# A state-space mixer's opening in eight steps of a pair of tiles, with its table stores issued by GpSimd

**Trace summary.** One profiled execution on the slowest core, in us unless ns is written; L12 is line 12 of the kernel. 1 busy time (PEld: TensorE's weight loads), 2 busy tenths in 40 slices (PEclk: granted clock), 3 DMA queues, 4 the chain that ended last, 5 costly groups with the idle time before them and its releaser, 6 DMA issues.

```text
span 1316.8 us, 26372 instructions
## 1 busy us (share of the span) xinstructions
PE 1116.3 (85%) x7747; PEld 886.2 (67%) x7748; DVE 984.3 (75%) x1596; ACT 568.4 (43%) x1285; POOL 304.1 (23%) x280
## 2 busy tenths in 40 slices
PE   4368995395879999999999999999999997499980
PEld 2246784384657778778777777787777784378860
DVE  5843332977678999998999999989989997534436
ACT  5511110458645454555546464645455455111110
POOL 1034553120001111111111111121111122266640
PEclk9779998697889999999999999999999998699995
DMA  9679545566683434333442423243334325885439
GB/s 357 230 299 413 168 163 165 204 115 159 206 213 91 113 95 117 106 92 95 120 106 74 125 88 114 84 117 106 99 96 120 82 82 198 311 332 165 159 122 380
DMA packets 113935, 213.33 MB, mean 162 GB/s; under 512 B 13759, under 2 KB 41003, under 8 KB 109511
## 3 DMA queue, kind: packets, MB, share of 16 engines
q1 hardware_dynamic: 96688, 150.59, 36.8%
q0 software_dynamic: 16896, 61.88, 14.4%
q10 hardware_dynamic: 278, 0.10, 0.0%
HBM read 149.60 MB, written 62.91 MB: 161 GB/s over the span
## 4 chain that ended last, share of the span: by engine, by line
PE 53%; DVE 27%; issue 10%; ACT 5%; DMA 3%; DVEq 1%; POOL 1%; SPq 0%; ACTq 0%; POOLq 0%
PE bank L530 16%; PE bank L1172 10%; PE bank L1078 10%; DVE x_c L1376 7%; PE bank L1041 3%; DVE xres L779 3%; PE bank L1105 3%; DVE wts L1398 3%; PE bank L519 2%; DVE x_c L1459 2%; DVE xres L1450 2%; PE bank L1090 2%; PE bank L1135 1%; DVE w_lo L1358 1%; DMA pair_rows<-mix_y_sb,mix_place 1%
## 5 line engine op out<-in xcount | busy, mean ns | idle before, releaser
L1078 PE MATMUL bank<-xn_hi,w_hi 128*128 128x512 f32 x512 | 207.8, 406 | 4.7 <-DVE w_lo L1358 4.7
L1078 PE MATMUL bank<-xn_lo,w_hi 128*128 128x512 f32 x512 | 201.1, 393 | 0.0
L1078 PE MATMUL bank<-xn_hi,w_lo 128*128 128x512 f32 x512 | 201.1, 393 | 0.0
L757 DVE TENSOR_TENSOR mix_y_sb<-bank,mix_eb 128x512 f32<-128x512 f32 x78 | 54.0, 692 | 171.8 <-issue 95.5
L1172 PE MATMUL bank<-wo_hi,y_both 128*128 128x512 f32 x512 | 169.0, 401 | 2.5 <-DVE y_both L1372 1.4
L1398 DVE TENSOR_TENSOR_SCAN wts<-a_flat,ident 128x512 f32<-128x512 f32 x128 | 163.2, 1276 | 4.0 <-DMA a_flat<-a_rows 4.0
L592 ACT CAST mix_xg_T_hi<-bank 128x512 fp32r<-128x512 f32 x78 | 45.8, 587 | 256.7 <-PE bank L519 256.7
L1376 DVE SCALAR_TENSOR_TENSOR x_c<-x_raw,par,x_c 128x512 f32<-128x512 f32 x192 | 143.2, 760 | 10.7 <-DVE x_c L1376 0.9
L1514 POOL TENSOR_TENSOR rs_grp<-v_grp,minus_half 128x4 f32<-128x4 f32 x32 | 58.6, 1831 | 358.8 <-DVE v_grp L1427 358.8
L1508 POOL TENSOR_TENSOR c_ring<-c_ring,e_ring 128x512 f32<-128x512 f32 x32 | 56.8, 1775 | 340.4 <-DMA e_ring<-e_rows 181.7
L1078 PEld LDWEIGHTS bank<-xn_hi,w_hi 128*128 128x128 f32 x512 | 97.0, 189 | 30.1 <-DVE w_lo L1358 5.1
(11 more groups left out here) (265 smaller groups left out, 2119.7 us busy)
## 6 DMA issues: line engine op xcount, KB each, us to landing
a_flat<-a_rows SPq DMA_DIRECT2D x128, 256.0 KB, 3.7
w_raw<-in_L_attn_W_in_dram SPq DMA_DIRECT2D x36, 256.0 KB, 3.9
mix_w_raw<-in_L_ffn_expert_w_dram SPq DMA_DIRECT2D x8, 1024.0 KB, 11.7
xn_rows<-mix_xn SPq DMA_DIRECT2D x8, 1024.0 KB, 7.6
w_parts_hi<-mix_w_hi SPq DMA_DIRECT2D x8, 1024.0 KB, 20.6
w_parts_lo<-mix_w_lo SPq DMA_DIRECT2D x8, 1024.0 KB, 22.9
mix_w_raw<-pair_rows SPq DMA_DIRECT2D x8, 1024.0 KB, 10.3
g_rows<-g_stage SPq DMA_DIRECT2D x16, 512.0 KB, 3.2
```

The costliest lines, as they stand in the source:

```text
L1078: last = nc.tensor.matmul(banks[i % 2][:], w_grp[pw][:, i, k, :], xn[px][:, k, b.tb * BLK:(b.tb + 1) * BLK], start=(k == 0 and n == 0), st ...
```

**Starting point.**

| what | value |
|---|---|
| median of 3 runs | 1319.13 us (1318.91 to 1320.59) |
| the profiled execution | 1318.82 us |
| its span | 1316.8 us, granted TensorE clock 0.928 of full speed |
| TensorE, VectorE, ScalarE, GpSimd busy | 85%, 75%, 43%, 23% of the span |
| TensorE in 345 to 360 us | busy 10.30 of 15.00 us |
| TensorE's idle time before `bank<-xn_hi,w_hi` (L1078), released by VectorE's `w_lo` (L1358), whole span | 4.7 us |
| VectorE `g_stage<-bank` (L1246), a pair at 378.23 us | 1.29 us |

**Task.**

```python
x = x + 0.5 * moe(layernorm(x))      # 8 experts, the best 2 per token
x = x + mixer(layernorm(x))
x = x + 0.5 * moe(layernorm(x))

def mixer(h):                         # 32 heads of 64, 8 groups, state of 32
    z, xBC, dt = split((h @ W_in + b_in) * mup)
    x, B, C = split(silu(causal_conv(xBC, conv_w, taps=4) + conv_b))
    dt = softplus(dt + dt_bias)
    a = exp(dt * -exp(A_log))
    s[t] = a[t] * s[t-1] + dt[t] * outer(x[t], B[t])
    y = (s @ C + D * x) * silu(z)
    y = y * rsqrt(mean(y * y in each group) + eps) * norm_w
    return y @ W_out + b_out
```

**Modification.** The opening goes pair by pair: steps 0 to 3 are the pair of groups 0 to 3 in the four quarters, steps 4 to 7 the pair of groups 4 to 7. B and C have four places instead of two: steps 2 and 3 use the buffer of the weights (`wts`), the others two pairs in a buffer of their own. The raw values of a tile have two places instead of four, and the weight tiles of the second pair are split into a buffer of W_out. TensorE projects two steps ahead of its products. The tiles of x and z of block 0 stand between the steps. The stores of g, b and C are issued by GpSimd, and the four transfers that add b_out to the residual come from the same queue behind steps 3 to 6. Before, they were issued as soon as each quarter was normalised. The turn of x waits for the last step's eviction, and the loads of block 0 wait for the first stores alone. The diff, cut; most of the removed lines, which are in the kernel before, are left out too:

```diff
...
+        def bc_slot(s, i2):
+            return (wts_pair if s in (2, 3) else bc_pair)[:, s % 2, i2, :]
+        def bc_last(s):
+            return s - 4 if s in (4, 5) else s - 2 if s >= 6 else None
+        def bc_raw_of(i2):
+            return bc_raw[:, 2 + i2, :]
+        wo_bc = [w[:, :, :].rearrange("p c d -> p (c d)").rearrange("p (i k n) -> p i k n", i=2, k=KD) for w in wo]
+        def bc_weights(part, i):
+            return w_grp[part][:, i, :, :] if i < 2 else wo_bc[part][:, i - 2, :, :]
...
+        def bc_tile(pe, s, i2):
+            j, q, m = s // NQ, s % NQ, 2 * s + i2
             if q == 0:
...
+                pe.wait_ge(bw_split, 2 * j + i2 + 1)
             pe.wait_ge(mid.xt_used, (q + 1) * QT)
...
+            if s >= BC_STEPS - 2:
+                pe.wait_ge(in_taken, 2 * (s - (BC_STEPS - 2)) + i2 + 1)
+            elif m >= 2:
                 pe.wait_ge(bc_taken, m - 1)
...
+        def bc_step(pe, s):
+            bc_tile(pe, s, 0)
+            bc_tile(pe, s, 1)
+        def bc_products(pe, s):
+            pe.wait_ge(bc_silu, 2 * s + 2)
             pe.wait_ge(mid.xt_used, NT)
...
+            if s:
+                pe.wait_ge(g_out[0], 2 * s)
+                pe.wait_ge(g_out[1], 2 * s)
+                pe.wait_ge(b_out_sb, s)
             for c in range(QT):
                 t = slice(c * P, (c + 1) * P)
                 for i in range(4):
                     rows = slice(i * NS, (i + 1) * NS)
...
+                    last = nc.tensor.matmul(banks[2 + i][:, t], bc_slot(s, 0)[rows, t], bc_slot(s, 1)[rows, t],
                                             start=True, stop=True)
...
         def in_tile(pe, b, i):
             if b.tb == 0:
                 pe.wait_ge(w_split, b.in_group(IN_TILES, i + 1))
-            if i in (ZA, ZB) or b.n == 1:
+            if b.first:
+                pe.wait_ge(bc_taken, 2 * (BC_STEPS - 3) + 1 + i)
+            elif i in (ZA, ZB):
                 pe.wait_ge(in_taken, b.count(IN_TILES, i - 1))
-            elif b.first:
-                pe.wait_ge(bc_taken, NQ * BC_TILES - 1 + i)
+            elif b.n == 1:
+                pe.wait_ge(bc_taken, 2 * BC_STEPS - 1 + i)
             else:
                 pe.wait_ge(out_added, b.plus(-2).count(QT, i + 2))
...
+        def bc_take(act, s, i2):
+            j, q, m = s // NQ, s % NQ, 2 * s + i2
+            n = 2 * i2 + j
             act.wait_ge(bc_done, m + 1)
...
+            was = bc_last(s)
+            if was is not None:
+                act.wait_ge(g_done, was + 1)
+                act.wait_ge(b_done, was + 1)
+                if i2:
+                    act.wait_ge(c_stored[was % 2], 16 * (was // 2 + 1))
+            if s:
+                act.wait_ge(bc_conv, m - 1)
             act.sem_inc(waited, 1)
...
+        def g_evict(engine, copy, s, half):
+            engine.wait_ge(g_done, s + 1)
+            if s:
+                engine.wait_ge(g_stored[half], 16 * s)
             engine.sem_inc(waited, 1)
             for i in (2 * half, 2 * half + 1):
                 copy(g_stage[:, i, :], banks[2 + i][:]).then_inc(g_out[half], 1)
...
+        def b_evict(act, s):
+            act.wait_ge(b_done, s + 1)
+            if s >= 2:
+                act.wait_ge(b_stored[s % 2], 16 * (s // 2))
             act.sem_inc(waited, 1)
...
+            nc.scalar.copy(b_stage[:, s % 2, :].rearrange("p (g c n) -> p g c n", g=4, c=QT),
                            banks[7][:].rearrange("p (c g n) -> p g c n", c=QT, g=4)).then_inc(b_out_sb, 1)
...
+            sp.wait_ge(a_made, 1)
+            for n in range(NQ):
+                rows = slice(n * NH, (n + 1) * NH)
+                sp.dma_start(a_rows[n * QT:(n + 1) * QT, :].rearrange("c (h t) -> h c t", h=NH), by_chunk(sp_c)[rows, :, :]).then_inc(a_stored, 16)
+                sp.dma_start(e_rows[rows, :], sp_b[rows, :]).then_inc(a_stored, 16)
             load_w(sp, 0, ZA)
             load_w(sp, 0, ZB)
             sp.wait_ge(a_stored, 2 * NQ * 16)
...
             sp.wait_ge(dt_turned, 1)
+            load_a(sp, b, 0)
+            load_a(sp, b, 1)
+            for stored in (g_stored[0], g_stored[1], b_stored[0], c_stored[0]):
+                sp.wait_ge(stored, 16)
             load_block(sp, b)
...
+            sp.wait_ge(bc_conv, 2 * BC_STEPS)
+            load_a(sp, b, 2)
+            load_a(sp, b, 3)
             load_wo(sp, 0)
...
+            for n in range(2):
+                sp.wait_ge(g_stored[n], 2 * 16)
+            sp.wait_ge(b_stored[1], 16)
+            sp.wait_ge(c_stored[1], 16)
             sync_block(sp, b)
+            for n in range(2):
+                sp.wait_ge(g_stored[n], BC_STEPS * 16)
+                sp.wait_ge(b_stored[n], BC_STEPS * 8)
+                sp.wait_ge(c_stored[n], BC_STEPS * 8)
...
+            bc_take(act, 0, 0)
+            bc_take(act, 0, 1)
             normalise(2)
             xn_hi(2)
...
             normalise(3)
             xn_hi(3)
...
             bc_take(act, 1, 0)
             bc_take(act, 1, 1)
             act.wait_ge(soft_in, 1)
             nc.scalar.activation(sp_c, sp_b, ACT.Exp, scale=-1.0).then_inc(soft_exp, 1)
             act.wait_ge(soft_exp, 1)
             nc.scalar.activation(sp_b, sp_c, ACT.Ln, bias=1.0).then_inc(soft_ln, 1)
...
+            bc_silu_part(act, 0, 0)
+            bc_silu_part(act, 0, 1)
+            bw_hi_part(act, 2)
+            bw_hi_part(act, 3)
+            for s in range(1, BC_STEPS):
+                if s + 1 < BC_STEPS:
+                    bc_take(act, s + 1, 0)
+                bc_silu_part(act, s, 0)
+                g_evict(act, nc.scalar.copy, s - 1, 0)
+                if s + 1 < BC_STEPS:
+                    bc_take(act, s + 1, 1)
+                bc_silu_part(act, s, 1)
+                b_evict(act, s - 1)
+                if s == 1:
+                    act.wait_ge(da_ready, 1)
+                    nc.scalar.activation(sp_c, sp_b, ACT.Exp).then_inc(a_near, 1)
+                    nc.scalar.activation(sp_d, sp_b, ACT.Exp, scale=1.0 / 32).then_inc(a_far, 1)
+                    for n in range(5):
+                        act.wait_ge(a_far, n + 1)
+                        nc.scalar.activation(sp_d, sp_d, ACT.Square).then_inc(a_far, 1)
+                if s == 2:
+                    split_w_hi(act, b, XA)
+                    split_w_hi(act, b, XB)
+                    act.wait_ge(dt_turned, 1)
+                    nc.scalar.copy(dt_tok[:], banks[6][:]).then_inc(dt_tok_made, 1)
+                if s == 4:
+                    take_in(act, b, XA)
+                    take_in(act, b, XB)
+                    split_w_hi(act, b, ZA)
+                    split_w_hi(act, b, ZB)
+                if s == 5:
+                    silu_x(act, b, 0)
+                    silu_x(act, b, 1)
+                    take_in(act, b, ZA)
+                    take_in(act, b, ZB)
+            g_evict(act, nc.scalar.copy, BC_STEPS - 1, 0)
+            b_evict(act, BC_STEPS - 1)
             act.wait_ge(dt_tok_made, 1)
             for c in range(QT):
                 tokens_x(act, b, c)
+            for n in range(2):
+                act.wait_ge(c_stored[n], BC_STEPS * 8)
...
             convolve_bc(dve, st, 0, 0)
             norm_lo(3)
             convolve_bc(dve, st, 0, 1)
...
             soft_plus()
...
+            convolve_bc(dve, st, 1, 0)
+            convolve_bc(dve, st, 1, 1)
             time_step()
...
+            g_evict(dve, nc.vector.tensor_copy, 0, 1)
+            bw_lo(2)
+            bw_lo(3)
+            for s in range(2, BC_STEPS):
+                convolve_bc(dve, st, s, 0)
+                convolve_bc(dve, st, s, 1)
+                if s == 2:
+                    decays()
+                if s == 5:
+                    convolve(dve, st, b, 0)
+                g_evict(dve, nc.vector.tensor_copy, s - 1, 1)
+                if s == 3:
+                    split_w_lo(dve, b, XA)
+                    split_w_lo(dve, b, XB)
+                if s == 5:
+                    split_w_lo(dve, b, ZA)
+                    split_w_lo(dve, b, ZB)
+                    convolve(dve, st, b, 1)
+                if s == 6:
+                    dve.wait_ge(ident4_made, GH)
+                    dve.wait_ge(g_done, 4)
+                    dve.wait_ge(b_done, 4)
+                    for n in range(2):
+                        dve.wait_ge(c_stored[n], 2 * 16)
+                    scan_decay(dve, b, 0)
+                    scan_decay(dve, b, 1)
+                    decay_b(dve, b, 0)
+                    weigh(dve, b, 0)
+            g_evict(dve, nc.vector.tensor_copy, BC_STEPS - 1, 1)
+            dve.wait_ge(g_out[1], 2 * BC_STEPS)
             nc.vector.memset(banks[4][:], 0.0).then_inc(bank4_cleared, 1)
             scan_decay(dve, b, 2)
             scan_decay(dve, b, 3)
             decay_b(dve, b, 1)
             weigh(dve, b, 1)
...
+            dve.wait_ge(g_stored[0], BC_STEPS * 16)
             dve.wait_ge(b_out_added, NQ * 16)
...
-            for q in range(NQ):
```

(169 more changed lines are left out.)

65 lines of the change are left out of this document (1 added, 64 removed).

**Effect.**

| | before | changed |
|---|---|---|
| median | 1319.9 us (1318.91 to 1322.83, 7 runs) | 1329.04 us (1325.78 to 1332.4, 7 runs) |
| span of the profiled execution | 1316.8 us | 1327.5 us |
| block 1's products inside chunks start at | 410.26 us | 420.00 us |

What follows compares the result with a forecast made beforehand. No single engine bounds the opening before; VectorE limits the gain, block 0 at 354 us at best. Waits of 24.3 us plus the store make 31.0 us; part returns, leaving 14 us and 1305 us, range 1292 to 1320 us.

Steps and rivals of the forecast that it cites:

- gain of the new order: Opening before block 0: evictions ahead of squares and steps by pairs start block 0 at about 370 us, 14 us earlier.
- the sum for what comes back: Opening: one-deep g_stage ring, about 7 us of GpSimd stores a step, and bias transfers sharing that queue return part of the gain.
- The strongest way to the other side: Opening: each bias transfer holds stores some 5 us more, block 0 starts near 391 us, kernel 1326 us; chance of slower 0.11.
- The term for GpSimd's issues: Steps of the opening: at a median 1.78 us per issue, four stores a step cost GpSimd about 7 us.
- The wait of 14.2 us for an eviction: Opening: TensorE waits 14.2 us for b_stage's eviction, which ScalarE reaches after exponentials and squares; part of 24.3 us of waits.
- about 10 us: Each step's round in the opening: eviction, two issues and some 5 us of landing, where two tiles take 5.48 us.

**Why the prediction was wrong.**

- The main cause. The change moved four transfers that add b_out to the residual, 1 MB each, from a stretch in which the DMA engines were otherwise idle into the last steps of the opening, the stretch before block 0. There the last eviction and block 0 wait for stores and loads that share the DMA engines with them. With these transfers alone put back early the kernel took 1311.65 us instead of 1329.04 us: 17.4 us, more than the 9.1 us by which the change lost. These 17.4 us are the larger part of the 24.0 us between the forecast of 1305 us and the measured time; the rest is a gain of the new order that was put too high.
- The step of the prediction that failed was the sum for what comes back, of the time won in the opening, through stores and bias transfers. It read that the bias transfers landed after 21.4 us and that they would share a queue with the stores, and still put block 0 at about 370 us, with the blocks behind it unchanged. The second half of block 0's first products started at 389.67 us, 5.3 us later than before the change, and inside block 0 VectorE waited another 9.68 us for the last store. The prediction never priced a transfer in engine time. The profile gives the price in a stretch where they run almost alone: 26.1 us of all 16 engines for 3.60 MB, so by estimate 7.6 us for one and 30 us for four. Without any bias transfer the engines were busy for 2% of the time from 262 to 300 us, but for 86% of the time from 360 to 385 us, where the last two were put. In the changed kernel VectorE's last eviction waited 14.7 us for a store, and the last store on the chain took 17.47 us to land.
- The strongest way to the other side was the one that happened: the prediction named 1326 us for it, with the steps a chain of stores and block 0 near 391 us, and measured were 1329.04 us and 389.67 us. It gave a slower kernel a chance of 0.11, too low for a term that it had not priced. Its mechanism was half right. It blamed the shared queue. With the stores moved to SyncE's queue and the transfers left late, the kernel took 1330.06 us, so the contention is not in that queue but in what all queues share, the DMA engines or a path behind them. It also spread the loss evenly over four transfers; against the kernel with all four early, the last two alone put late cost 14.8 us, the first two alone 6.7 us.
- The term for GpSimd's issues, about 7 us for the four stores of a step, was over-sized. A store of g took 0.7 us to issue, not the 1.78 us taken over from the bias transfers, and with early transfers stores by GpSimd and by SyncE gave 1311.65 and 1312.74 us.
- That the new order of steps gains was right, and its size was off. The forecast was 14 us, all of it before block 0. With the bias transfers early it is 7.7 us by the medians (ratio 0.9937, interval 0.9917 to 0.9957), and with none at all the ratio is 0.9953 (0.9934 to 0.9972), so what was missing is not due to them. Of the 7.7 us only 3.0 us are there in block 0, whose second half of products started at 381.41 us instead of 384.37 us; 6.0 us are there when block 1 starts its own. The wait of 14.2 us for an eviction is gone. In the run with early transfers two other waits for evictions of b, 7.9 us together, have come, and two of the eight steps, those with block 0's tiles of x and z, took 15.2 and 16.3 us each (between ScalarE's evictions of g at 324.85, 340.00 and 356.33 us), where the prediction counted about 10 us. A store of g stayed on the chain before the last eviction, at 8.58 us against 6.73 us before the change: its staging buffer still holds one pair. Which of these holds the rest of the forecast stays open; a second place in that buffer was not tried.

**What to carry to other kernels.**

Before a transfer is moved to "later", price it in time of the DMA engines (share of the engines times the stretch, where it runs nearly alone) and look at what the engines do in the new place; one that adds into its destination took 7.25 us for each MB here. In a stretch in which the DMA engines idled such transfers were free here, though nobody needed them yet: 1311.65 us with them there and 1313.97 us without any. Another issuing engine or queue did not help (1330.06 against 1329.04 us). The last stretch before block 0 was the dearest place, 14.8 us for two transfers against 6.7 us for two issued earlier.

**What the runs showed that was not expected.**

- The adding transfers run at about 138 GB/s of engine time (3.60 MB in 26.1 us), while the same engines reached 426 GB/s in a slice of the changed kernel, at 378 us, after one of these transfers had landed and with plain stores and loads under way. The Trainium skill, DMA: Bandwidth & Descriptors, "Anatomy of one DMA — SWDGE (gpsimd) path", gives a fit for one transfer of 2.0 us plus the bytes at 436 GB/s. An estimate from that page would be 4.4 us for 1 MB. The trace has 7.6 us of engine time by the estimate above, and in the changed kernel landings of 10.6 us at the least, with other transfers under way. The measurement decides; how much of the difference is the adding and how much the company, no run here tells.
- Whether GpSimd's or SyncE's queue had the stores made no difference that can be measured: 1.1 us with the bias transfers early and 1.0 us with them late.
- Half the bytes late near the end (1326.49 us) cost about twice as much as the same bytes issued 21 to 32 us earlier (1318.31 us): 14.8 against 6.7 us.
